# Factorization-machine kernel: squares weighted by quads of gathers instead of pairs and single gathers, and the results stored once by rows

## The chip, the cores and the metric

One core of one Trainium2 chip. The metric is device microseconds of one execution of the program. The five engines that the document speaks of are PE (TensorE; its weight loads are shown as PEld), DVE (VectorE), ACT (ScalarE), POOL (GpSimd) and SP (SyncE, used here only to issue DMAs). "STT" is short for the DVE instruction scalar_tensor_tensor.

## The reference

For each of 2048 samples, 32 fields each pick one row of 496 numbers out of their own table of 1250 rows, and the row is scaled by the sample's value for that field. The second-order term is half of (square of the sum over fields, minus the sum over fields of the squares); beside it stands one hidden layer with ReLU. Both are multiplied by one column of weights.

```python
gathered = table[idx] of every field        # (2048, 32, 496)
e  = gathered * xv[:, :, None]
s  = jnp.sum(e, axis=1)
qi = 0.5 * (s * s - jnp.sum(e * e, axis=1))  # (2048, 496)
h  = relu(xv @ W1 + b1)                      # (2048, 1024)
y  = concatenate([qi, h], axis=1) @ W2 + b2  # (2048, 1)
```

All is float32.

## The kernel before, in words

The work is cut into 16 blocks of 128 samples. One gather is one indirect DMA that brings 128 rows of 496 numbers (4 samples with 32 fields each) into the 128 partitions. Four gathers are a "quad" (16 samples), and a block has 8 quads: 512 gathers in all. The tile `gathered` holds 8 quads, a whole block; a quad's place is filled again for the next block.

The order of the work is written out by hand, one instruction stream for each engine, with semaphores between them:

- POOL (lines 122 to 136) issues the gathers, one instruction each. From the second block on it waits ahead of each quad until the same quad of the block before has been squared (`squared`, by ACT) and summed (`summed`, by PE). So POOL can be at most 8 quads ahead of the slower of the two. POOL reads the row numbers of a gather from `index_rows`, a tile in SBUF.
- ACT (lines 143 to 158) squares the gathered rows by pairs of gathers (line 151), from SBUF into the PSUM tile `squares`, which holds one quad. Ahead of each pair it waits for the pair's two DMAs and for DVE to have used the pair of the quad before. At the end of a block it waits for PE's sums of that block and squares them (line 157, `sum_squared`).
- PE (lines 171 to 197) adds the scaled rows of a quad by four matmuls with tiles of 32 columns (line 180; each shows as two weight loads and two matmuls in the trace). After quad 2 it does the hidden layer (line 193), and it sums the norms of the block before over fields (line 167).
- DVE (lines 250 to 292) takes each gather of a quad by itself: one STT (line 255) multiplies the squares (PSUM) by -0.5 and by the weights `w2_all` (SBUF), and its accumulator output gives the sum over the 496 numbers in `norms`. An accumulator read follows each STT in the trace. Around these stand the weights of the next block (line 220), the hidden layer's STT (line 267), and at a block's end the scaling of the norms (lines 272 and 277), the STT on `sum_squared` (line 284, both tensors in SBUF), the sum of the parts (line 289) and, two quads later, `finish` (line 228), which writes the block's column of `y`.
- SP (lines 111 to 114) stores each block's column `y[:, i]` as soon as it is there: 128 partitions with one number of 4 bytes each.

```python
for half in range(pairs):                                   # ACT, lines 145 to 152
    act.wait_ge(fetched[s][half], (i + 1) * pair_arrived)
    if i + s > 0:
        act.wait_ge(normed, (i * quads + s - 1) * GROUPS + pairs * (half + 1))
    nc.scalar.activation(squares[:, pair, 0:dim], gathered[:, s, pair], ACT.Square)
```

Of the kernel before, what the change touches and what calls it, by code (L numbers as in the profile page):

```python
# [5 lines left out]
ALU = mybir.AluOpType  # L6
# [4 lines left out]
P = 128  # L11
# [4 lines left out]
def fm_kernel(nc, index, value, value_t, emb, w1, b1, w2, b2, out):  # L16
# [11 lines left out]
    halves = hidden // 512  # L28
    pairs = 2
    pair_arrived = 16 * GROUPS // pairs  # L30
    assert per * quads == COLS and gathers == blocks * in_block and dim <= 512

    with ExitStack() as ctx:
# [20 lines left out]

        weighted = sb("weighted", [P, GROUPS + halves + 1, 512])
        w2_all = sb("w2_all", [P, dim + hidden])
# [24 lines left out]
        weights_ready = sem("weights_ready")  # L81
        fetched = [[sem(f"fetched{s}_{half}") for half in range(pairs)] for s in range(quads)]
        squared = sem("squared")
        normed = sem("normed")
        summed = sem("summed")
# [8 lines left out]
        partial_ready = sem("partial_ready")  # L94
        y_ready = sem("y_ready")
        stored = sem("stored")

        block = ctx.enter_context(nc.Block())

        @block.sync  # L100
        def _(sp):
            sp.dma_start(index_raw[:, 0:in_block], index[:, 0:in_block]).then_inc(first_loaded, 16)
            sp.dma_start(values[:, 0], value).then_inc(values_loaded, 16)
            sp.dma_start(index_raw[:, in_block:gathers], index[:, in_block:]
                         ).then_inc(index_loaded, 16)
            sp.dma_start(w2_all[:], w2.rearrange("n o -> o n").to_broadcast([P, dim + hidden])
                         ).then_inc(w2_loaded, 16)
            sp.dma_start(parts[:, 1 + halves:], b2.to_broadcast([P, 1])).then_inc(w2_loaded, 16)

            by_block = out.rearrange("(c p) o -> p (c o)", p=P)  # L110
            for i in range(blocks):
                sp.wait_ge(y_ready, i + 1)
                sp.dma_start(by_block[:, i:i + 1], y[:, i:i + 1]).then_inc(stored, 16)
            sp.wait_ge(stored, 16 * blocks)

        @block.gpsimd
        def _(pool):
            for b in range(per):
                nc.gpsimd.iota(first_row[b * fields:(b + 1) * fields, :], [[0, 1]], base=0,
                               channel_multiplier=vocab,  # L120
                               allow_small_or_imprecise_dtypes=True).then_inc(rows_known, 1)
            for i in range(blocks):
# [14 lines left out]

        @block.scalar
        def _(act):
# [3 lines left out]
            for i in range(blocks):  # L143
                for s in range(quads):
                    for half in range(pairs):
                        pair = slice(pairs * half, pairs * half + pairs)
                        act.wait_ge(fetched[s][half], (i + 1) * pair_arrived)
                        if i + s > 0:

                            act.wait_ge(normed, (i * quads + s - 1) * GROUPS + pairs * (half + 1))  # L150
                        nc.scalar.activation(squares[:, pair, 0:dim],  # L151
                                             gathered[:, s, pair], ACT.Square).then_inc(squared, 1)

# [7 lines left out]
        def _(pe):  # L161
# [9 lines left out]
            for i in range(blocks):  # L171
                pe.wait_ge(weights_ready, i + 1)
                for s in range(quads):
                    for half in range(pairs):
                        pe.wait_ge(fetched[s][half], (i + 1) * pair_arrived)
                    if s == 0 and i > 0:
# [10 lines left out]
                    if s == 2:  # L187
# [8 lines left out]
                        last.then_inc(hidden_ready, 1)  # L196
            sum_norms(blocks - 1)

        @block.vector
        def _(dve):  # L200
# [16 lines left out]
            def refill_weights(i):  # L217
# [6 lines left out]
                last.then_inc(weights_ready, 1)  # L224

            def finish(i):
                dve.wait_ge(norm_ready, i + 1)
# [16 lines left out]
            dve.wait_ge(index_loaded, 16)  # L244
            rows_of(slice(in_block, gathers))
            dve.wait_ge(w1_loaded, 48)
            nc.vector.memset(value_rows[fields:fields + 1, :], 1.0).then_inc(ones_ready, 1)  # L247
            dve.wait_ge(w2_loaded, 32)

            for i in range(blocks):  # L250
                for s in range(quads):
                    for j in range(GROUPS):
                        if j % pairs == 0:
                            dve.wait_ge(squared, (i * quads + s) * pairs + j // pairs + 1)
                        nc.vector.scalar_tensor_tensor(  # L255
                            weighted[:, j, 0:dim], squares[:, j, 0:dim], -0.5, w2_all[:, 0:dim],
                            ALU.mult, ALU.mult, accum_out=norms[:, s, j:j + 1]).then_inc(normed, 1)
                    if s == 1 and i > 0:
# [5 lines left out]
                    if s == 4:  # L264
                        dve.wait_ge(hidden_ready, i + 1)
                        for h in range(halves):
                            nc.vector.scalar_tensor_tensor(  # L267
                                weighted[:, GROUPS + h, :], hidden_ps[:, h, :], 0.0,
                                w2_all[:, dim + h * 512:dim + (h + 1) * 512], ALU.max, ALU.mult,
                                accum_out=parts[:, 1 + h:2 + h]).then_inc(hidden_used, 1)  # L270
                dve.wait_ge(normed, (i + 1) * in_block)
                nc.vector.tensor_tensor(  # L272
                    norms_scaled[:].rearrange("p s j -> p (s j)"),
                    norms[:].rearrange("p s j -> p (s j)"),
                    values[:, 1, i * in_block:(i + 1) * in_block], ALU.mult).then_inc(scaled, 1)
                dve.wait_ge(scaled, i + 1)
# [7 lines left out]
                nc.vector.scalar_tensor_tensor(  # L284
                    weighted[:, GROUPS + halves, 0:dim], sum_squared[:, 0:dim], 0.5, w2_all[:, 0:dim],
                    ALU.mult, ALU.mult, accum_out=parts[:, 0:1]).then_inc(sum_squared_used, 1)
# [4 lines left out]
            dve.wait_ge(partial_ready, blocks)  # L291
            finish(blocks - 1)

# [31 lines left out]
```

## Time and profile before

| what | value |
|---|---|
| median of 3 runs | 766.7 us (766.59 to 767.79) |
| time of the profiled execution | 767.93 us |
| its span, first to last instruction | 766.1 us |
| busy in the span: PE, DVE, ACT, POOL | 45%, 50%, 34%, 64% |
| mean granted TensorE clock | 0.655 of full speed |
| DMA: moved, mean rate | 132.08 MB, 172 GB/s |

The times of all rows are microseconds (the mean of one instruction in a group is in ns). In a timeline a row is: start, duration, engine, line, operation, output<-inputs, count, and in brackets how long the engine sat idle ahead of it and what ended that. "issue" there means that the engine waited for nothing that the profile shows.

### The profile page before, as it was taken

Reading aid. Unit: us, or ns where it says so; the run is one execution under the profiler, and the core shown is the slowest. Engines: PE = TensorE matmul, PEld = TensorE weight load, DVE = VectorE, ACT = ScalarE, POOL = GpSimd, SP = SyncE. Lnnn points to the kernel's source line nnn. Section 1 sums busy time; section 2 is a strip of 40 time slices with the busy share of each in tenths; the row PEclk is TensorE's granted clock in tenths of the full one; section 3 lists DMA queues with packets and bytes.
Section 4 is the critical chain, followed back from the end, with each engine's and each line's share of the span. In section 5 each row is a group of like instructions: output and inputs, shape, how many; then the busy total and the mean of one; then the engine's idle time right before and its main releaser. Section 6 shows DMA issues by size and latency. Waiting matters only on the chain.

```text
span 766.1 us, 4980 instructions
## 1 busy us (share of the span) xinstructions
PE 347.1 (45%) x1120; PEld 71.6 (9%) x1120; DVE 382.1 (50%) x1328; ACT 263.7 (34%) x273; POOL 486.7 (64%) x520
## 2 busy tenths in 40 slices
PE   1546344354354535435354354535445353364440
PEld 0101001010010101001010010101001010010100
DVE  6416437172743728255292643728255282643754
ACT  2315225052523415233162523415143151522542
POOL 6774757657575765757577575765757577575730
PEclk9999556566575756756566565855657556565765
DMA  7774958758677786957868577786857868678730
GB/s 222 203 202 125 204 145 136 250 158 144 206 202 142 201 161 183 170 177 201 168 178 158 186 204 143 200 152 189 182 163 200 167 178 188 156 205 138 201 109 0
DMA packets 35919, 132.08 MB, mean 172 GB/s; under 512 B 10865, under 2 KB 10993, under 8 KB 35858
## 3 DMA queue, kind: packets, MB, share of 16 engines
q0 software_dynamic: 32768, 130.06, 69.7%
q1 hardware_dynamic: 3024, 1.31, 0.7%
q10 hardware_dynamic: 98, 0.40, 0.2%
q8 instruction: 9, 0.15, 0.1%
q14 instruction: 20, 0.16, 0.1%
HBM read 131.72 MB, written 0.01 MB: 172 GB/s over the span
## 4 chain that ended last, share of the span: by engine, by line
DVE 37%; issue 36%; another core or an unknown queue 11%; ACT 7%; POOL 6%; DMA 1%; ACTq 0%; POOLq 0%; DVEq 0%
DVE weighted L255 31%; ACT squares L151 7%; POOL gathered L133 6%; DVE weighted L267 2%; DVE weights L220 1%; DVE weighted L284 1%; DMA gathered<-emb,index_rows 1%; DVE norms_scaled L272 0%; DMA index_raw<-index 0%; DVE partial L289 0%; DVE y L228 0%; ACTq L150 0%; DVE norms_spread L277 0%; ACT sum_squared L157 0%
## 5 line engine op out<-in xcount | busy, mean ns | idle before, releaser
L133 POOL DMA_INDIRECT gathered<-emb,index_rows x512 | 486.0, 949 | 248.5 <-issue 146.5
L180 PE MATMUL sum_ps<-gathered,weights 128*32 128x496 f32 x1024 | 308.0, 883 | 399.0 <-issue 366.4
L255 DVE SCALAR_TENSOR_TENSOR weighted<-squares,w_all 128x496 f32<-128x496 f32 x512 | 317.2, 671 | 268.4 <-issue 220.6
L151 ACT ACTIVATE squares<-gathered 128x992 f32<-128x992 f32 x256 | 255.8, 1001 | 488.2 <-remote 264.9
L180 PEld LDWEIGHTS sum_ps<-gathered,weights 128*32 128x32 f32 x1024 | 51.9, 137 | 621.2 <-issue 620.9
L255 DVE DVE_READ_ACCUMULATOR weighted<-squares,w_all 128x1 f32 x512 | 42.4, 83 | 22.4 <-issue 22.0
L220 DVE TENSOR_TENSOR weights<-values,own_row 128x16 f32<-128x16 f32 x128 | 15.9, 172 | 41.7 <-issue 41.3
L267 DVE SCALAR_TENSOR_TENSOR weighted<-hidden_ps,w_all 128x512 f32<-128x512 f32 x32 | 20.9, 687 | 31.2 <-remote 27.9
L193 PE MATMUL hidden_ps<-w_b,value_rows 33*128 33x512 f32 x64 | 34.0, 654 | 0.0
L193 PEld LDWEIGHTS hidden_ps<-w_b,value_rows 33*128 33x128 f32 x64 | 11.6, 202 | 27.4 <-issue 27.4
L167 PE MATMUL norm_ps<-ones,norms_spread 128*128 128x1 f32 x32 | 9.4, 363 | 9.8 <-DVE norms_spread L277 9.8
L167 PEld LDWEIGHTS norm_ps<-ones,norms_spread 128*128 128x128 f32 x32 | 8.0, 312 | 35.6 <-issue 22.5
L284 DVE SCALAR_TENSOR_TENSOR weighted<-sum_squared,w_all 128x496 f32<-128x496 f32 x16 | 10.7, 668 | 0.0
L157 ACT ACTIVATE sum_squared<-sum_ps 128x496 f32<-128x496 f32 x16 | 9.1, 567 | 0.0
L277 DVE TENSOR_TENSOR norms_spread<-norms_scaled,own_row 128x128 f32<-128x128 f32 x16 | 4.7, 292 | 0.5
L267 DVE DVE_READ_ACCUMULATOR weighted<-hidden_ps,w_all 128x1 f32 x32 | 2.7, 83 | 2.1 <-issue 2.1
L272 DVE TENSOR_TENSOR norms_scaled<-norms,values 128x32 f32<-128x32 f32 x16 | 3.3, 203 | 0.6
L228 DVE TENSOR_TENSOR y<-partial,norm_ps 128x1 f32<-128x1 f32 x16 | 2.4, 152 | 2.1 <-issue 2.0
L289 DVE TENSOR_REDUCE partial<-parts 128x1 f32<-128x4 f32 x16 | 2.5, 157 | 0.6
L151 ACT ACT_TABLE_LOAD x1 | 1.3, 1283 | 2.1 <-issue 2.1
L247 DVE MEMSET value_rows<- 1x2048 f32 x1 | 1.8, 1765 | 0.5 <-issue 0.5
L235 DVE MEMSET weights<- 128x2048 f32 x1 | 1.8, 1765 | 0.4 <-issue 0.4
(14 smaller groups left out, 5.8 us busy)
## 6 DMA issues: line engine op xcount, KB each, us to landing
gathered<-emb,index_rows POOLq DMA_INDIRECT x512
w_all<-w SPq DMA_DIRECT2D x1, 760.0 KB
values<-value SPq DMA_DIRECT2D x1, 256.0 KB, 2.9
value_rows<-value_t ACTq DMA_DIRECT2D x1, 256.0 KB
out<-y SPq DMA_DIRECT2D x16, 0.5 KB
index_raw<-index SPq DMA_DIRECT2D x1, 240.0 KB, 5.2
w_b<-w ACTq DMA_DIRECT2D x1, 128.0 KB
index_raw<-index SPq DMA_DIRECT2D x1, 16.0 KB, 2.6
```

What stands on the lines that cost most here:

```text
L133: nc.gpsimd.indirect_dma_start(out=gathered[:, s, j, :], out_offset=None, in_=emb, in_offset=bass.IndirectOffsetOnAxis(ap=index_rows[:, g: ...
L151: nc.scalar.activation(squares[:, pair, 0:dim], gathered[:, s, pair], ACT.Square).then_inc(squared, 1)
L157: nc.scalar.activation(sum_squared[:, 0:dim], sum_ps[:, 0:dim], ACT.Square).then_inc(sum_squared_ready, 1)
L167: nc.tensor.matmul(norm_ps[:, 0:1], norms_spread[:], ones[:], start=True, stop=True).then_inc(norm_ready, 1)
L180: last = nc.tensor.matmul(sum_ps[j * COLS:(j + 1) * COLS, 0:dim], weights[:, i % 2, s, j, :], gathered[:, s, j, :], start=(s == 0), stop=( ...
L193: last = nc.tensor.matmul(hidden_ps[:, h, :], value_rows[:, i * P:(i + 1) * P], w1_b1[:, h * 512:(h + 1) * 512], start=True, stop=True)
L220: last = nc.vector.tensor_tensor(weights[:, i % 2, s, :, s * per:(s + 1) * per], values[:, 0, at].unsqueeze(2).to_broadcast([P, GROUPS, per]),
L255: nc.vector.scalar_tensor_tensor(weighted[:, j, 0:dim], squares[:, j, 0:dim], -0.5, w2_all[:, 0:dim], ALU.mult, ALU.mult, accum_out=norms[ ...
L267: nc.vector.scalar_tensor_tensor(weighted[:, GROUPS + h, :], hidden_ps[:, h, :], 0.0, w2_all[:, dim + h * 512:dim + (h + 1) * 512], ALU.ma ...
L272: nc.vector.tensor_tensor(norms_scaled[:].rearrange("p s j -> p (s j)"), norms[:].rearrange("p s j -> p (s j)"), values[:, 1, i * in_block ...
L277: nc.vector.tensor_tensor(norms_spread[:], norms_scaled[:].rearrange("p s j -> p j s").unsqueeze(3).to_broadcast([P, GROUPS, quads, per]), ...
L284: nc.vector.scalar_tensor_tensor(weighted[:, GROUPS + halves, 0:dim], sum_squared[:, 0:dim], 0.5, w2_all[:, 0:dim], ALU.mult, ALU.mult, ac ...
```

## The change

The pairs go. Each quad has one semaphore for its four DMAs. ACT squares a whole quad with one instruction, into SBUF instead of PSUM; there are two such tiles, used in turn. DVE multiplies the whole quad by `w2_all` (read over again for each of the four gathers) with one tensor_tensor, in place, and sums it over the 496 numbers with one tensor_reduce that gives four norms; the factor -0.5 moves into the scaling of the norms. The per-block stores go: at the end PE turns `y` (128 by 16) with one matmul against an identity, DVE copies the 16 rows to SBUF, and SP stores them with one DMA. For the identity POOL makes one more iota and DVE one more comparison, both in the setup.

```diff
-        squares = psum("squares", [P, GROUPS, 512])
+        squares = sb("squares", [P, 2, GROUPS, dim])
+        column_less_row = sb("column_less_row", [P, P])
+        identity = sb("identity", [P, P])
+        y_rows = sb("y_rows", [blocks, P])
 # SP
-            for i in range(blocks):
-                sp.wait_ge(y_ready, i + 1)
-                sp.dma_start(by_block[:, i:i + 1], y[:, i:i + 1]).then_inc(stored, 16)
-            sp.wait_ge(stored, 16 * blocks)
+            sp.wait_ge(y_rows_ready, 1)
+            sp.dma_start(out.rearrange("(c p) o -> c (p o)", p=P), y_rows[:]).then_inc(stored, 16)
+            sp.wait_ge(stored, 16)
 # POOL
+            nc.gpsimd.iota(column_less_row[:], [[1, P]], base=0, channel_multiplier=-1, ...)
-                        pool.wait_ge(squared, ((i - 1) * quads + s + 1) * pairs)
+                        pool.wait_ge(squared, (i - 1) * quads + s + 1)
-                        ).then_inc(fetched[s][j // pairs], 16)
+                        ).then_inc(fetched[s], 16)
 # ACT
-                    for half in range(pairs):
...
+                    act.wait_ge(fetched[s], (i + 1) * quad_arrived)
+                    if i * quads + s > 1:
+                        act.wait_ge(normed, i * quads + s - 1)
+                    nc.scalar.activation(squares[:, s % 2], gathered[:, s], ACT.Square
+                                         ).then_inc(squared, 1)
 # PE
-                    for half in range(pairs):
-                        pe.wait_ge(fetched[s][half], (i + 1) * pair_arrived)
+                    pe.wait_ge(fetched[s], (i + 1) * quad_arrived)
+            pe.wait_ge(identity_ready, 1)
+            pe.wait_ge(y_ready, blocks)
+            nc.tensor.matmul(norm_ps[0:blocks, P:2 * P], y[:], identity[:], start=True, stop=True
+                             ).then_inc(y_turned, 1)
 # DVE
-                    for j in range(GROUPS):
-                        if j % pairs == 0:
-                            dve.wait_ge(squared, (i * quads + s) * pairs + j // pairs + 1)
-                        nc.vector.scalar_tensor_tensor(
-                            weighted[:, j, 0:dim], squares[:, j, 0:dim], -0.5, w2_all[:, 0:dim],
-                            ALU.mult, ALU.mult, accum_out=norms[:, s, j:j + 1]).then_inc(normed, 1)
+                dve.wait_ge(squared, i * quads + s + 1)
+                nc.vector.tensor_tensor(
+                    squares[:, s % 2], squares[:, s % 2],
+                    w2_all[:, 0:dim].unsqueeze(1).to_broadcast([P, GROUPS, dim]), ALU.mult
+                    ).then_inc(squares_weighted, 1)
+                dve.wait_ge(squares_weighted, i * quads + s + 1)
+                nc.vector.tensor_reduce(norms[:, s], squares[:, s % 2], mybir.AxisListType.X, ALU.add
+                                        ).then_inc(normed, 1)
+            dve.wait_ge(y_turned, 1)
+            nc.vector.tensor_copy(y_rows[:], norm_ps[0:blocks, P:2 * P]).then_inc(y_rows_ready, 1)
```

The scaling of the norms at a block's end becomes an STT with the factor -0.5, and the identity's comparison, `tensor_scalar(identity, column_less_row, 0.0, None, is_equal)`, stands in DVE's setup.

## Rows read from the trace of the kernel before

**Rows 1.** Page, busy time of each engine over the span
```profile
PE 347.1 (45%) x1120; PEld 71.6 (9%) x1120; DVE 382.1 (50%) x1328; ACT 263.7 (34%) x273; POOL 486.7 (64%) x520
```
**Rows 2.** Groups by line, whole span: busy, mean ns | idle ahead, what ended it
```profile
L133 POOL DMA_INDIRECT gathered<-emb,index_rows x512 | 486.0, 949 | 248.5 <-issue 146.5 <-remote 52.6 <-PE sum_ps L180 40.6
L255 DVE SCALAR_TENSOR_TENSOR weighted<-squares,w_all 128x496 f32<-128x496 f32 x512 | 317.2, 671 | 268.4 <-issue 220.6 <-ACT squares L151 47.7
L151 ACT ACTIVATE squares<-gathered 128x992 f32<-128x992 f32 x256 | 255.8, 1001 | 488.2 <-remote 264.9 <-issue 105.7 <-DVE weighted L255 97.6
```
**Rows 3.** Waits of POOL: total, times, longest
```profile
POOL gathered L133 <- remote: 52.6, 12, 7.8
POOL gathered L133 <- PE sum_ps L180: 40.6, 19, 6.2
```
**Rows 4.** Timeline, POOL around a stop between two gathers
```profile
310.74 0.95 POOL L133 DMA_INDIRECT gathered<-emb,index_rows  x1 [0.30 <-issue]
...
337.81 0.94 POOL L133 DMA_INDIRECT gathered<-emb,index_rows  x1 [6.13 <-remote]
```
**Rows 5.** PE's weight loads: timeline at 308, then the group of 310.5 to 332
```profile
308.14 0.16 PEld L180 LDWEIGHTS sum_ps<-gathered,weights 128*32 128x32 f32 x8 [0.76 <-issue]
...
L180 PEld LDWEIGHTS sum_ps<-gathered,weights 128*32 128x32 f32 x8 | 1.0, 122 | 20.1 <-issue 20.1
```
**Rows 6.** Timelines at 70, 486 and 718: a DVE product of two SBUF tensors beside POOL
```profile
70.66 0.67 DVE L284 SCALAR_TENSOR_TENSOR weighted<-sum_squared,w_all 128x496 f32<-128x496 f32 x1
71.18 0.97 POOL L133 DMA_INDIRECT gathered<-emb,index_rows  x1 [0.30 <-issue]
...
486.61 0.67 DVE L284 SCALAR_TENSOR_TENSOR weighted<-sum_squared,w_all 128x496 f32<-128x496 f32 x1
486.90 1.20 POOL L133 DMA_INDIRECT gathered<-emb,index_rows  x1 [0.30 <-issue]
...
718.35 0.67 DVE L284 SCALAR_TENSOR_TENSOR weighted<-sum_squared,w_all 128x496 f32<-128x496 f32 x1
718.75 1.09 POOL L133 DMA_INDIRECT gathered<-emb,index_rows  x1 [0.30 <-issue]
```
**Rows 7.** Groups by line: the nearest forms of the new instructions
```profile
L243 DVE TENSOR_TENSOR values<-values 128x512 f32<-128x512 f32 x1 | 0.7, 679 | 0.0
L220 DVE TENSOR_TENSOR weights<-values,own_row 128x16 f32<-128x16 f32 x128 | 15.9, 172 | 41.7 <-issue 41.3
L289 DVE TENSOR_REDUCE partial<-parts 128x1 f32<-128x4 f32 x16 | 2.5, 157 | 0.6
L235 DVE MEMSET weights<- 128x2048 f32 x1 | 1.8, 1765 | 0.4 <-issue 0.4
L157 ACT ACTIVATE sum_squared<-sum_ps 128x496 f32<-128x496 f32 x16 | 9.1, 567 | 0.0
```
**Rows 8.** Timeline at the start: first gather, then a pair's second gather and ACT
```profile
4.56 1.09 POOL L133 DMA_INDIRECT gathered<-emb,index_rows  x1 [3.03 <-DVE index_rows L214]
...
13.65 0.95 POOL L133 DMA_INDIRECT gathered<-emb,index_rows  x1 [0.30 <-issue]
...
17.28 1.00 ACT L151 ACTIVATE squares<-gathered 128x992 f32<-128x992 f32 x1 [1.50 <-DMA gathered<-emb,index_rows]
```
**Rows 9.** Timeline: a block's store; then a window, last columns PE clock, DMA share, GB/s
```profile
318.79 0.33 SPq L113 DMA_DIRECT2D out<-y  x1
...
324.00:328.00 4.00, 1.48 (x2) 0.13 (x1) 1.28 (x4) 1.00 (x1) 3.01 (x4) 0.50 0.51 38
```
**Rows 10.** The end: closing work; SP's wait for the last store; a 16 KB load's landing
```profile
754.75 0.19 DVE L272 TENSOR_TENSOR norms_scaled<-norms,values 128x32 f32<-128x32 f32 x1
...
756.09 0.16 DVE L228 TENSOR_TENSOR y<-partial,norm_ps 128x1 f32<-128x1 f32 x1
...
SPq L33 <- DMA out<-y: 9.1, 1, 9.1
...
index_raw<-index SPq DMA_DIRECT2D x1, 16.0 KB, 2.6
```

More of the change, by code:

```diff
@@ L28, in fm_kernel @@
     halves = hidden // 512
-    pairs = 2
-    pair_arrived = 16 * GROUPS // pairs
+    quad_arrived = 16 * GROUPS
     assert per * quads == COLS and gathers == blocks * in_block and dim <= 512
@@ L53, in fm_kernel @@
         gathered = sb("gathered", [P, quads, GROUPS, dim])
-        weighted = sb("weighted", [P, GROUPS + halves + 1, 512])
+        weighted = sb("weighted", [P, halves + 1, 512])
+        squares = sb("squares", [P, 2, GROUPS, dim])
         w2_all = sb("w2_all", [P, dim + hidden])
@@ L81, in fm_kernel @@
         weights_ready = sem("weights_ready")
-        fetched = [[sem(f"fetched{s}_{half}") for half in range(pairs)] for s in range(quads)]
+        fetched = [sem(f"fetched{s}") for s in range(quads)]
         squared = sem("squared")
+        squares_weighted = sem("squares_weighted")
         normed = sem("normed")
@@ L95, in fm_kernel @@
         y_ready = sem("y_ready")
+        identity_ready = sem("identity_ready")
+        y_turned = sem("y_turned")
+        y_rows_ready = sem("y_rows_ready")
         stored = sem("stored")
@@ L108, in _ @@
             sp.dma_start(parts[:, 1 + halves:], b2.to_broadcast([P, 1])).then_inc(w2_loaded, 16)
-            by_block = out.rearrange("(c p) o -> p (c o)", p=P)
-            for i in range(blocks):
-                sp.wait_ge(y_ready, i + 1)
-                sp.dma_start(by_block[:, i:i + 1], y[:, i:i + 1]).then_inc(stored, 16)
-            sp.wait_ge(stored, 16 * blocks)
+            sp.wait_ge(y_rows_ready, 1)
+            sp.dma_start(out.rearrange("(c p) o -> c (p o)", p=P), y_rows[:]).then_inc(stored, 16)
+            sp.wait_ge(stored, 16)
         @block.gpsimd
@@ L121, in _ @@
                                allow_small_or_imprecise_dtypes=True).then_inc(rows_known, 1)
+            pool.wait_ge(rows_known, per)
+            nc.gpsimd.iota(column_less_row[:], [[1, P]], base=0, channel_multiplier=-1,
+                           allow_small_or_imprecise_dtypes=True).then_inc(rows_known, 1)
             for i in range(blocks):
@@ L144, in _ @@
                 for s in range(quads):
-                    for half in range(pairs):
[L146 to L152, printed above, removed]
+                    act.wait_ge(fetched[s], (i + 1) * quad_arrived)
[3 more added lines that the diff above has]
+                                         ).then_inc(squared, 1)
                 act.wait_ge(summed, (i + 1) * quads)
@@ L224, in refill_weights, with weight_squares, sum_squares @@
                 last.then_inc(weights_ready, 1)
+            def weight_squares(i, s):
+                dve.wait_ge(squared, i * quads + s + 1)
[3 more added lines that the diff above has]
+                    ).then_inc(squares_weighted, 1)
+            def sum_squares(i, s):
+                dve.wait_ge(squares_weighted, i * quads + s + 1)
+                nc.vector.tensor_reduce(norms[:, s], squares[:, s % 2], mybir.AxisListType.X, ALU.add
+                                        ).then_inc(normed, 1)
             def finish(i):
@@ L245, in _ @@
             rows_of(slice(in_block, gathers))
+            dve.wait_ge(rows_known, per + 1)
+            nc.vector.tensor_scalar(identity[:], column_less_row[:], 0.0, None, ALU.is_equal
+                                    ).then_inc(identity_ready, 1)
             dve.wait_ge(w1_loaded, 48)
@@ L251, in _ @@
                 for s in range(quads):
-                    for j in range(GROUPS):
-                        if j % pairs == 0:
-                            dve.wait_ge(squared, (i * quads + s) * pairs + j // pairs + 1)
-                        nc.vector.scalar_tensor_tensor(
-                            weighted[:, j, 0:dim], squares[:, j, 0:dim], -0.5, w2_all[:, 0:dim],
-                            ALU.mult, ALU.mult, accum_out=norms[:, s, j:j + 1]).then_inc(normed, 1)
+                    weight_squares(i, s)
+                    sum_squares(i, s)
                     if s == 1 and i > 0:
@@ L267, in _ @@
                             nc.vector.scalar_tensor_tensor(
-                                weighted[:, GROUPS + h, :], hidden_ps[:, h, :], 0.0,
+                                weighted[:, h, :], hidden_ps[:, h, :], 0.0,
                                 w2_all[:, dim + h * 512:dim + (h + 1) * 512], ALU.max, ALU.mult,
                                 accum_out=parts[:, 1 + h:2 + h]).then_inc(hidden_used, 1)
-                dve.wait_ge(normed, (i + 1) * in_block)
-                nc.vector.tensor_tensor(
+                dve.wait_ge(normed, (i + 1) * quads)
+                nc.vector.scalar_tensor_tensor(
                     norms_scaled[:].rearrange("p s j -> p (s j)"),
-                    norms[:].rearrange("p s j -> p (s j)"),
-                    values[:, 1, i * in_block:(i + 1) * in_block], ALU.mult).then_inc(scaled, 1)
+                    norms[:].rearrange("p s j -> p (s j)"), -0.5,
+                    values[:, 1, i * in_block:(i + 1) * in_block], ALU.mult, ALU.mult
+                    ).then_inc(scaled, 1)
                 dve.wait_ge(scaled, i + 1)
@@ L284, in _ @@
                 nc.vector.scalar_tensor_tensor(
-                    weighted[:, GROUPS + halves, 0:dim], sum_squared[:, 0:dim], 0.5, w2_all[:, 0:dim],
+                    weighted[:, halves, 0:dim], sum_squared[:, 0:dim], 0.5, w2_all[:, 0:dim],
                     ALU.mult, ALU.mult, accum_out=parts[:, 0:1]).then_inc(sum_squared_used, 1)
```

## The prediction, made before the changed kernel ran

> **What bounds the kernel now.** I began with the page. No engine is near full: POOL is the busiest with 64% [rows 1]. The groups by line show why that share misleads. Each of the 512 gathers takes POOL 0.95 us, and 0.30 us more pass before the next one starts [rows 2, 4], so a gather costs POOL 1.25 us even where nothing holds it: 512 x 1.25 = 640 us of the 766.1 us span. Then the waits: beyond those short gaps POOL stops for 52.6 + 40.6 = 93 us [rows 3], in about 15 stops like the one of 6.1 us at 337.81 [rows 4]. The first gather starts at 4.56 us [rows 8]. That leaves 766.1 - 4.6 - 640 - 93 = 28 us for the end, after POOL's last turn. So the bound is POOL's stream of gathers, and anything that makes one gather longer is paid 512 times with no cover.
>
> What makes the stops? POOL waits for PE's sums of the quad eight places back. PE loads the eight weight sets of a quad within 0.2 us at 308 us, but in the stretch from 310.5 to 332 it needs 21.5 us for as many, and nearly all of its idle time there is "issue" [rows 5]: it waits for nothing that the profile shows. Then POOL runs eight quads ahead and stops. I call these stretches slow spells; their cause is not in the trace, only that they end soon after POOL has stopped.
>
> **The change part by part.**
>
> *The product.* One tensor_tensor of 1984 elements takes the place of the multiplying half of four STTs. From 16 to 512 elements the tensor_tensor grows from 172 to 679 ns [rows 7], 1.02 ns an element, so 679 + 1472 x 1.02 = 2.18 us. *The sum* is one tensor_reduce; the only row has 4 elements and 157 ns. With the same slope it takes 2.18 us; from below, a memset of 2048 elements takes 1.77 us [rows 7]. I take 2.2. Together 4.4 us a quad, where four STTs took about 4 x 0.67 = 2.7 us. Eight quads are 35 us, and all other DVE work is at most (382.1 - 317.2) / 16 = 4 us a block [rows 1, 2]: 39 us, just under the 40 us that POOL needs for a block. DVE alone would not be the bound.
>
> *What the product does to POOL* is the term that decides. Before, an STT on a quad had one operand in PSUM; the new product reads both from SBUF. The kernel has such an instruction already, once a block: the STT of line 284, 0.67 us long. Eleven gathers of the trace start under it, the first at 71.18 and the last at 718.75 [rows 6]. They start 0.52, 0.29 and 0.40 us after their STT and take 0.97, 1.20 and 1.09 us, that is 0.02, 0.25 and 0.14 longer than the usual 0.95. 0.54 is the STT's 0.67 less 0.13; so the product of 2.18 us keeps POOL out for about 2.05 us. POOL starts a gather every 1.25 us, so one always falls under it, 0 to 1.25 us after the product began, and is held for 2.05 to 0.80 us. The phase depends on latencies that I can't fix to 0.3 us, so I take the middle, 1.43 us a quad: 128 x 1.43 = **183 us** on POOL, with the ends 128 x 0.80 = 102 and 128 x 2.05 = 262. It is paid in full, since POOL bounds.
>
> The Trainium skill's page SBUF — State Buffer, section Who interferes with whom, has the rule: a DVE instruction with two SBUF inputs contends with a GpSimd instruction that reads SBUF, one fully blocking the other; the rows agree. The same section says that a probe saw tensor_tensor not stall DMA, because descriptor generation needs the write interface (marked as inferred); by that the 183 us would be nothing, which is the second rival.
>
> *ACT.* 496 elements take 0.57 us and 992 take 1.00 [rows 2, 7]; on that slope 1984 take 1.87. One such instruction a quad instead of 2 x 1.00, far under POOL's pace. It now starts after the fourth gather, but two tiles let it run ahead of DVE. What it delays is `squared`, on which POOL waits only eight quads later: nothing.
>
> *PE* loses one wait a quad; its loads and matmuls stay. *The setup's* iota falls into POOL's wait before 4.56 us, and the comparison into DVE's before its first squares: nothing, and without that cover under 1 us.
>
> *The stores.* Fifteen of sixteen go. After the one issued at 318.79 the DMA rate falls to 38 GB/s for four microseconds, against 172 over the span [rows 9]. PE was in a slow spell then and could not have used the data, so I count no gain in the middle. Nothing else is queued on SP. At the end, the last store of 128 x 4 bytes is waited for 9.1 us [rows 10]; the new one has 16 rows of 512 bytes. Between the 2.6 us of a 16 KB load [rows 10] and 9.1 I take 3, nearest to the load because the pieces are long. The turning matmul and the copy add about 0.8 us.
>
> *The slow spells.* POOL's own slowing spreads the gathers and the instructions of all engines; DVE issues 2 instead of 8 records a quad, ACT 1 instead of 2, PE as many as before. What this does to the spells no row shows: between nothing gone (93 us of stops remain) and all gone. In some 46 us from stop to stop (15 in the span), 6 are the stop and some 21 the spell [rows 4, 5]; so POOL runs about 19 us at full pace before a spell sets in, and 6 us without POOL end it. What builds up is then little more than what drains away, and a pace lower by 1.43 / 6.43 = 22% should keep it from building up: an inference, not a row. I take all gone.
>
> **The sum.** 4.6 + 640 + 183 = 827.6 is the end of POOL's last turn, so the last gather starts at 826.3. From a gather's start to ACT 3.6 us [rows 8] (829.9), ACT 1.9 and DVE 4.4 (836.2), the block's closing work up to the result 1.5 [rows 10] (837.7), turning and copy 0.8, store 3, closing 0.3: span 841.8. The profiled execution took 1.8 us more than its span, and 1.2 us more than the median of the runs: 841.8 + 1.8 - 1.2 = 842.4; I round up to **845** for a rest of the spells.
>
> **The rivals.**
> - *The holding comes, and the slow spells stay.* For: PE's own instructions are nearly as many, and a spell gives PE one quad in 21 us, far slower than POOL's new pace as well. Against: the lower pace. Stops of 6 us, once in about nine quads, are 14 x 6 = 84, less the products that then run while POOL stands anyway (14 x 1.4 = 20): 845 + 64, about **910** (870 to 930).
> - *The holding doesn't come (faster).* The place is the gather's read of its row numbers while the product runs; the price falls from 1.43 us a quad to nothing. Without spells the sum is 845 - 183, about **662**; with all of today's stops about 760, since DVE then works off its last quads at 4.4 instead of 2.7 us. I put 720 between them. The holding decides from 0.82 us a quad: (766.7 - 662) / 128 = 0.82; under it the change is faster, over it slower. Against: the eleven held gathers. For: they lie under STTs of 496 elements, and no tensor_tensor of 1984 is in the trace.
> - *The holding falls partly into stops that POOL has anyway*, or its phase settles near the lower end: 770 to 812.
>
> **How the numbers follow.** Forecast 0.64, spells stay 0.22, no holding 0.10, partial 0.04. The forecast's own range is 812 to 872 (1.2 to 1.65 us a quad, since the phase wanders and the mean of 128 seldom lies at an end). Taking in most of the first rival the range is 808 to 915. A measurement here tells 0.2% (1.5 us) from no change. Faster is the second rival without its slow edge, 0.09; the same 0.02; slower 0.89.
>
> **What would show it.** The mean of a gather at line 133 should rise from 949 to about 1300 ns, with single gathers of 1.7 to 3.0 us, one in each quad, each ending soon after a product; the product and the sum at 2.2 us each; ACT at 1.9; no windows under 100 GB/s in the middle; POOL's stops beyond the 0.30 gaps close to zero, or 60 to 85 us if the spells stay. The end after POOL's last turn should be near 14 us instead of 28. A mean of 950 ns at line 133 would show the forecast wrong at its main step; a product much under 2 us, its size.

## The result and the profile after

The changed kernel takes 831.7 us (median of nine runs, 829.1 to 833.5) where the kernel before takes 766.7 beside it on the same chip: a ratio of 1.0839, with an interval of 1.0811 to 1.0867. It is slower, by 65 us. The prediction was 845 us in a range from 808 to 915, with "slower" at 0.89. The profiled execution took 831.25 us, its span 829.5.

First the page of the kernel after, busy time of each engine. Against [rows 1], DVE and POOL have risen by 244 and 170 us, ACT and PE have not:

```profile
PE 308.5 (37%) x1122; PEld 53.0 (6%) x1122; DVE 626.4 (76%) x562; ACT 248.3 (30%) x145; POOL 656.9 (79%) x521
```

The groups by line of the kernel after (busy us and mean ns of one, then the idle time ahead and what ended it) answer to [rows 2]:

```profile
L143 POOL DMA_INDIRECT gathered<-emb,index_rows x512 | 656.0, 1281 | 158.5 <-issue 155.7 <-DVE index_rows L225 2.8
L240 DVE TENSOR_TENSOR squares<-squares,w_all 128x1984 f32<-128x1984 f32 x128 | 284.8, 2225 | 189.7 <-ACT squares L159 189.4
L248 DVE TENSOR_REDUCE norms<-squares 128x4 f32<-128x1984 f32 x128 | 284.2, 2220 | 4.4
L159 ACT ACTIVATE squares<-gathered 128x1984 f32<-128x1984 f32 x128 | 237.7, 1857 | 569.0 <-DMA gathered<-emb,index_rows 569.0
```

One number decides: the mean gather has gone from 949 to 1281 ns, and nothing in a gather's work has changed. DVE's 626 us look like a bound, but DVE still waits 189 us for ACT, and ACT waits 569 us for gathers to land: everything downstream waits for POOL.

The waits of the kernel after, in total, times and longest, answer to [rows 3]:

```profile
POOL gathered L143 <- issue: 155.7, 511, 0.3
POOL gathered L143 <- DVE index_rows L225: 2.8, 1, 2.8
```

The 93 us in which POOL waited for buffers (90 beyond the 0.305 us gaps) are gone. There are 511 gaps of at most 0.3 us and the wait at the start, no stop in between.

The timeline of the kernel after, DVE's product beside the gather that started under it, three times (start, duration):

```profile
299.63 2.23 DVE L240 TENSOR_TENSOR squares<-squares,w_all 128x1984 f32<-128x1984 f32 x1 [1.59 <-ACT squares L159]
300.69 1.99 POOL L143 DMA_INDIRECT gathered<-emb,index_rows  x1 [0.30 <-issue]
...
305.05 2.23 DVE L240 TENSOR_TENSOR squares<-squares,w_all 128x1984 f32<-128x1984 f32 x1 [0.94 <-ACT squares L159]
305.48 2.61 POOL L143 DMA_INDIRECT gathered<-emb,index_rows  x1 [0.30 <-issue]
...
317.97 2.22 DVE L240 TENSOR_TENSOR squares<-squares,w_all 128x1984 f32<-128x1984 f32 x1
318.08 2.92 POOL L143 DMA_INDIRECT gathered<-emb,index_rows  x1 [0.30 <-issue]
```

Do the sum of [rows 6] again. The gathers start 1.06, 0.43 and 0.11 us after their product and are 1.04, 1.66 and 1.97 us longer than 0.95. The two numbers add up to 2.10, 2.09 and 2.08. A gather that starts under the product is let go 2.1 us after the product began, whenever it started itself; that is the product's 2.225 less 0.13, the same 0.13 as under the STT. Over the whole trace 127 of the 128 products hold a gather, and what the gathers take beyond 0.946 us adds up to 172 us, or 1.34 us a quad.

The end of the kernel after, from the last gather on:

```profile
813.82 2.53 POOL L143 DMA_INDIRECT gathered<-emb,index_rows  x1 [0.30 <-issue]
...
826.45 0.16 DVE L253 TENSOR_TENSOR y<-partial,norm_ps 128x1 f32<-128x1 f32 x1
826.75 0.59 PE L207 MATMUL norm_ps<-identity,y 128*16 128x128 f32 x2 [0.48 <-DVE y L253]
827.37 0.28 DVE L319 COPY y_rows<-norm_ps 16x128 f32<-16x128 f32 x1 [0.77 <-PE norm_ps L207]
827.68 0.36 SPq L120 DMA_DIRECT2D out<-y_rows  x1
```

From the last gather's start to the end of the span are 15.7 us. Before, the last gather started at 735.1 and the span ended 31.0 us later. So the account is short: POOL's last turn comes 78.7 us later, the end after it is 15.3 us shorter, and the span is 63.4 us longer. The 78.7 us are 168 us more of holds up to that start (172 less 1.6 in the last gather itself and the 2 that the kernel before had) less the 90 us of stops that went.

### The profile page after: what moved, and what is told of

Same layout as the page of the kernel before. It is cut to its first block, busy times and chain, and to the rows that moved or that the text cites. A ratio compares the mean times of both kernels' runs of the same rounds, so it can differ in the third digit from the quotient of the medians.

```text
span 829.5 us, 3821 instructions
## 1 busy us (share of the span) xinstructions
PE 308.5 (37%) x1122; PEld 53.0 (6%) x1122; DVE 626.4 (76%) x562; ACT 248.3 (30%) x145; POOL 656.9 (79%) x521
## 4 chain that ended last, share of the span: by engine, by line
POOL 79%; issue 19%; DMA 1%; DVE 1%; POOLq 1%; ACT 0%; PE 0%; DVEq 0%
POOL gathered L143 79%; DMA gathered<-emb,index_rows 1%; DMA index_raw<-index 0%; DVE squares L240 0%; DVE norms L248 0%; POOLq L32 0%; POOLq L140 0%; ACT squares L159 0%; DVE weighted L309 0%; PE norm_ps L207 0%; DVE index_rows L225 0%; DVE y_rows L319 0%; DVE index_wrap L222 0%; DVE norms_scaled L296 0%; DVE index_wrap L220 0%
## 5 line engine op out<-in xcount | busy, mean ns | idle before, releaser
L143 POOL DMA_INDIRECT gathered<-emb,index_rows x512 | 656.0, 1281 | 158.5 <-issue 155.7
L187 PE MATMUL sum_ps<-gathered,weights 128*32 128x496 f32 x1024 | 240.7, 1033 | 513.3 <-DMA gathered<-emb,index_rows 513.3
L240 DVE TENSOR_TENSOR squares<-squares,w_all 128x1984 f32<-128x1984 f32 x128 | 284.8, 2225 | 189.7 <-ACT squares L159 189.4
L159 ACT ACTIVATE squares<-gathered 128x1984 f32<-128x1984 f32 x128 | 237.7, 1857 | 569.0 <-DMA gathered<-emb,index_rows 569.0
L248 DVE TENSOR_REDUCE norms<-squares 128x4 f32<-128x1984 f32 x128 | 284.2, 2220 | 4.4
L187 PEld LDWEIGHTS sum_ps<-gathered,weights 128*32 128x32 f32 x1024 | 26.2, 140 | 700.0 <-DMA gathered<-emb,index_rows 592.3
L200 PE MATMUL hidden_ps<-w_b,value_rows 33*128 33x512 f32 x64 | 60.5, 1097 | 0.0
L200 PEld LDWEIGHTS hidden_ps<-w_b,value_rows 33*128 33x128 f32 x64 | 18.6, 321 | 42.4 <-issue 42.4
L231 DVE TENSOR_TENSOR weights<-values,own_row 128x16 f32<-128x16 f32 x128 | 12.2, 169 | 0.0
L296 DVE SCALAR_TENSOR_TENSOR norms_scaled<-norms,values 128x32 f32<-128x32 f32 x16 | 3.1, 192 | 0.5
```

Source lines behind the costliest of these rows:

```text
L143: nc.gpsimd.indirect_dma_start(out=gathered[:, s, j, :], out_offset=None, in_=emb, in_offset=bass.IndirectOffsetOnAxis(ap=index_rows[:, g: ...
L159: nc.scalar.activation(squares[:, s % 2], gathered[:, s], ACT.Square).then_inc(squared, 1)
L187: last = nc.tensor.matmul(sum_ps[j * COLS:(j + 1) * COLS, 0:dim], weights[:, i % 2, s, j, :], gathered[:, s, j, :], start=(s == 0), stop=( ...
L200: last = nc.tensor.matmul(hidden_ps[:, h, :], value_rows[:, i * P:(i + 1) * P], w1_b1[:, h * 512:(h + 1) * 512], start=True, stop=True)
L231: last = nc.vector.tensor_tensor(weights[:, i % 2, s, :, s * per:(s + 1) * per], values[:, 0, at].unsqueeze(2).to_broadcast([P, GROUPS, per]),
L240: nc.vector.tensor_tensor(squares[:, s % 2], squares[:, s % 2], w2_all[:, 0:dim].unsqueeze(1).to_broadcast([P, GROUPS, dim]), ALU.mult).th ...
```

## The experiments

My theory was the prediction's: the product keeps POOL from starting a gather, and the stops go because POOL is slower. The rivals were that DVE's longer work, or the fewer and larger instructions, had done one or the other. Each run is compared with the kernel before on the same chip (763 to 767 us).

**Squares back in PSUM.** The changed kernel, except that the product now has one operand in PSUM. Its result goes to an SBUF tile of its own, and the squares have one buffer again, so ACT waits until the product of the quad before is done:

```
-        squares = sb("squares", [P, 2, GROUPS, dim])
+        products = sb("products", [P, 2, GROUPS, dim])
+        squares = psum("squares", [P, GROUPS, 512])
...
-                    squares[:, s % 2], squares[:, s % 2],
+                    products[:, s % 2], squares[:, :, 0:dim],
```

> Leaves nothing out. Theory (the product's two SBUF operands hold POOL at a gather's start): with the squares back in PSUM the product has one SBUF operand, the hold of 172 us in all is gone, a gather's mean is 949 to 960 ns again. What the time is then depends on the slow spells: 660 us if fewer instructions keep them away, 735 to 765 us if only POOL's slower pace did. Rival (DVE's 4.4 us a quad, not the hold, sets the pace): the mean of a gather stays near 1280 ns or POOL stops instead, and the time stays at 825 to 835 us.

Measured: 762.4 us, ratio 0.9943 (0.9914 to 0.9973). Its groups by line:

```profile
L144 POOL DMA_INDIRECT gathered<-emb,index_rows x512 | 486.5, 950 | 242.3 <-issue 146.4 <-remote 83.8 <-PE sum_ps L188 4.7
L241 DVE TENSOR_TENSOR products<-squares,w_all 128x1984 f32<-128x1984 f32 x128 | 283.7, 2217 | 11.0 <-ACT squares L160 7.6 <-issue 3.3
```

The product is as long as before (2217 ns), the gather is back at 950, and with that POOL's stops are back too ("remote" 83.8). That shows the holding and its place, and takes away two rivals: DVE's 4.4 us a quad aren't the bound, and fewer, larger instructions of DVE and ACT don't end the stops.

**w2 in PSUM.** Here the squares stay in SBUF and the product goes back over them; only the other operand moves:

```
+            step(nc.vector.tensor_copy(w2_ps[:, 0:dim], w2_all[:, 0:dim]))
...
-                    w2_all[:, 0:dim].unsqueeze(1).to_broadcast([P, GROUPS, dim]), ALU.mult
+                    w2_ps[:, 0:dim].unsqueeze(1).to_broadcast([P, GROUPS, dim]), ALU.mult
```

> The changed kernel with w2 copied once into a PSUM tile, and the product reading it there; squares stay in SBUF in two buffers, and the product goes back over them. Theory: POOL is held only while both operands of a DVE instruction come from SBUF, so one of them in PSUM is enough: gathers of 0.95 us again, no holds, POOL back at 40 us a block, and with that the stops: 750 to 765 us. Rival: it is the product's writing of 1984 columns over SBUF, or only the squares' reads, that count: the holds stay and the run takes 825 to 840 us.

Measured: 762.8 us, ratio 0.9939 (0.9905 to 0.9973). From its groups by line:

```profile
L144 POOL DMA_INDIRECT gathered<-emb,index_rows x512 | 486.0, 949 | 243.3 <-issue 152.6 <-remote 81.7 <-PE sum_ps L188 5.8
```

No holds, though the product writes its 1984 columns over SBUF as in the changed kernel. So it is neither the writing nor the squares' reads by themselves: POOL is held while *both* operands come from SBUF. One copy and one changed operand give back all that the change lost.

**The product in four instructions.**

```
+                for j in range(GROUPS):
+                    nc.vector.tensor_tensor(
+                        squares[:, s % 2, j], squares[:, s % 2, j], w2_all[:, 0:dim], ALU.mult
+                        ).then_inc(squares_weighted, 1)
```

> The changed kernel with the product of a quad in four instructions of 496 columns. Theory: a held gather is let go when the instruction that holds it has read its last input, so a gather waits at most about 0.55 us at a time and some 0.3 to 0.6 us a quad are lost instead of 1.34; the last gather starts near 690 to 720 us and the run takes 705 to 735 us if POOL's stops stay away at that pace, up to 90 us more if they return. Rival: the four products follow each other so closely that POOL stays held through all of them; then held gathers last over 1.8 us, the sum of the holds stays near 172 us and the run takes 825 to 845 us.

Measured: 766.9 us (ten executions from 755.7 to 772.6), ratio 0.9990 (0.9941 to 1.0038). The trace is of the fastest of them. Its timeline, four products in one row and the gathers under them:

```profile
307.50 2.42 DVE L241 TENSOR_TENSOR squares<-squares,w_all 128x496 f32<-128x496 f32 x4
...
307.71 1.28 POOL L143 DMA_INDIRECT gathered<-emb,index_rows  x1 [0.30 <-issue]
309.29 1.45 POOL L143 DMA_INDIRECT gathered<-emb,index_rows  x1 [0.30 <-issue]
```

Though the four products follow each other without a gap, a gather slips in between two of them: it is 0.33 and 0.50 us too long here, and of 208 held gathers 204 lose at most 0.52 us. So the hold belongs to one instruction and ends with it. But often two gathers a quad are held (208 in 128 quads); the holds add up to 91 us where I had counted 38 to 77. Stops add only 5 us here, so it is by the holds that the time missed the 705 to 735.

**One store at the end, alone.** The kernel before with the turning matmul, the copy and the single store of the change:

```
-            by_block = out.rearrange("(c p) o -> p (c o)", p=P)
-            for i in range(blocks):
-                sp.wait_ge(y_ready, i + 1)
-                sp.dma_start(by_block[:, i:i + 1], y[:, i:i + 1]).then_inc(stored, 16)
+            sp.wait_ge(y_rows_ready, 1)
+            sp.dma_start(out.rearrange("(c p) o -> c (p o)", p=P), y_rows[:]).then_inc(stored, 16)
```

> The kernel before with the one store at the end alone. Theory (the stores matter only at the end): SP's wait falls from 9.1 to 1.0 us, turning and copy add 1, the stops of POOL stay near 92 us: 757 to 761 us. Rival (the stores' stalls of the DMA feed the stops of POOL): the stops shrink too, 690 to 745 us.

Measured: 758.2 us, ratio 0.9916 (0.9892 to 0.9940), as the theory had it. The stops are as before (68.6 + 24.5 us in its waits) and the last gather starts at 735.0, as before; the end after it is 22.7 us instead of 31.0. In the kernel before, the stores inside the run cost nothing; the last one did.

**The changed kernel with the stores by block.** The same lines, put back the other way:

> The changed kernel with a store for each block again, as before. Theory: the late gathers are covered by the 8 quads that POOL may be ahead, only the end pays: 836 to 842 us. Rival (each store delays the gathers by some 5 us, and POOL with them): 15 x 5 = 75 us more, about 905 us.

Measured: 856.5 us, ratio 1.1200 (1.1165 to 1.1235): a miss. From its groups by line:

```profile
L145 POOL DMA_INDIRECT gathered<-emb,index_rows x512 | 674.1, 1317 | 158.3 <-issue 155.1 <-DVE index_rows L223 2.6 <-PE sum_ps L189 0.3
```

6.5 us of the 25 lie at the end (22.2 us after the last gather's start, not 15.7), as expected. The other 18 are in the gathers: 512 x (1317 - 1281) ns. POOL has no more stops than without the stores, so what grew is the holds, 190 us instead of 172. The held gathers start 0.60 us after their product on average, where in the changed kernel it is 0.75; 127 x 0.15 makes up the 18 us. So with the stores the phase between products and gathers is another; why, I can't show.

**The kernel before, POOL slowed.** All its instructions and stores stay; POOL gets one more instruction a quad:

```
+                        if j == 2:
+                            pool.wait_ge(idled, i * quads + s)
+                            nc.gpsimd.iota(scratch[:], [[1, 1500]], base=0, channel_multiplier=0,
+                                           allow_small_or_imprecise_dtypes=True).then_inc(idled, 1)
```

> The kernel before with an iota of about 1.4 us on POOL in each quad, so POOL has the changed kernel's pace with the instructions of before. Leaves nothing out. If the slower pace alone removes the slow spells: no stops of POOL, 4.6 + 640 + 183 + 17 = about 845 us. If the fewer instructions removed them: stops of 60 to 90 us remain, 905 to 935 us.

Measured: 827.7 us, ratio 1.0812 (1.0783 to 1.0842). Its waits:

```profile
POOL gathered L139 <- issue: 120.9, 457, 0.3
POOL gathered L139 <- ACT squares L157: 16.4, 54, 0.3
```

No stop over 0.3 us. POOL's slower pace by itself ends the slow spells, with every small instruction of the kernel before still there. The run stayed under the 845 mainly because the iota delays the next gather by 1.26 us and not by 1.43.

**How slow must POOL be?** If a little were enough, a kernel faster than both would follow. The same iota with 300 and 700 columns, on the kernel with one store, and with 300 on the one with squares in PSUM:

> The kernel before with one store at the end, and an iota of 300 columns on POOL ahead of the third gather of each quad, worth by the 1500-column one about 0.26 us a quad or 33 us in all. If the stops come with POOL's full pace and a small slowing is enough, the stops (92 us) go and the run takes 695 to 705 us, below both kernels. If they need the engines' work to fall by as much as in the changed kernel (1.27 us a quad), they stay: 770 to 795 us.

> The same with an iota of 700 columns, about 0.59 us a quad or 76 us in all. If the stops go at this pace: 735 to 750 us. If they stay in full: 825 to 840 us. Between: the pace at which they go lies near this one.

> Whole quads with the squares in PSUM (no held gathers), one store at the end, and the iota of 300 columns on POOL in each quad, about 33 us in all. If the small slowing is enough to keep the stops away (86 us without it): 690 to 710 us. If not: 780 to 800 us.

Measured: 756.0 us (0.9887, interval 0.9825 to 0.9950), 757.2 us (0.9893, 0.9858 to 0.9929) and 763.9 us (0.9983, 0.9943 to 1.0022). Neither side came out: the stops shrank by as much as the iota added. The waits on PE and on "remote" of the one with 700 columns:

```profile
POOL gathered L147 <- remote: 12.5, 8, 3.1
POOL gathered L147 <- PE sum_ps L194: 8.3, 7, 2.9
```

This made me form another theory: there is a floor. I put POOL's own time for a block of 32 gathers (mean gather and 0.305 us of gap, and what the iota adds between two) beside the time that a block took (from the first gather's start to the last, over 511, times 32). Each row is from one profiled execution, up to 11 us off its kernel's median:

```
kernel                                    POOL's own   a block took   (us)
before, half the rows (below)                 38.7         45.8
before, half of each row (below)              40.2         45.4
before                                        40.1         45.7
before, one store                             40.1         45.7
quads, squares in PSUM                        40.2         45.4
quads, w2 in PSUM                             40.1         45.4
before, one store, iota of 300                42.3         46.1
quads, squares in PSUM, iota of 300           42.4         45.4
before, one store, iota of 700                45.1         46.1
quads, product in four                        45.7         46.0
before, iota of 1500                          50.4         50.3
changed kernel                                50.8         50.7
changed kernel, stores by block               51.9         51.8
```

In these kernels, under 45 to 46 us a block nothing that POOL does matters, and over it all of it does. The stops are what is left between POOL's own time and the floor.

**What is the floor made of?** Three tries. More semaphore updates, on the engine that is idle (SP), in the changed kernel:

```
+            for k in range(blocks * quads):
+                sp.wait_ge(summed, k + 1)
+                for n in range(30):
+                    sp.sem_inc(extra, 1)
```

> The changed kernel, and SP, which is idle there, adds 30 increments of an unused semaphore after every quad of PE (3840 in all; the kernel's own are about 557 a block, 512 of them the gathers' sixteen each). Theory: what slows the kernels at about 46 us a block is a limit on semaphore updates, some 12.5 a us by the kernels with stops (582 in 46.0 us); then a block of 1037 updates needs about 83 us, or at the least the stops come back, and the run takes over 900 us. Rival: it is the gathers' own rate (rows or bytes), and the updates of other engines are only late because of it; then nothing changes: 828 to 836 us.

Half of each row, and half the rows, in the kernel before with one store:

```
-                            out=gathered[:, s, j, :], out_offset=None, in_=emb,
+                            out=gathered[:, s, j, 0:dim // 2], out_offset=None, in_=half_emb,
```

> The kernel before with one store at the end, and gathers of half rows (248 columns of the table seen as twice as many rows; the other half of the tile is set to zero once and the arithmetic runs at full width, so the sums are of other numbers). As many gathers, rows and increments, half the bytes. If the limit of 46 us a block is one of bytes moved, the stops go and the block takes POOL's 40 us: 665 to 680 us. If it is one of counts (gathers, rows, semaphore updates), the stops stay and the run takes 750 to 765 us.

```
-                            out=gathered[:, s, j, :], out_offset=None, in_=emb,
-                            in_offset=bass.IndirectOffsetOnAxis(ap=index_rows[:, g:g + 1], axis=0),
+                            out=gathered[0:64, s, j, :], out_offset=None, in_=emb,
+                            in_offset=bass.IndirectOffsetOnAxis(ap=index_rows[0:64, g:g + 1], axis=0),
```

> The kernel before with one store at the end, each gather fetching only the rows of partitions 0 to 63 (the other 64 partitions of the tile are set to zero once, so half the rows are left out of the sums). As many gathers and increments, half the rows and bytes. If a gather on POOL stays near 0.95 us and what limits a block to 46 us is the number of gathers or of their increments, the stops stay: 745 to 765 us. If it is the number of rows, the stops go and the run takes 665 to 680 us, or less if POOL's gathers shorten too (at 0.6 us each about 490 us).

Measured: 832.2 us for the first (1.0903, 1.0793 to 1.1014), where the theory wanted over 900: 3840 more updates cost nothing that shows. The added ones are 240 a block, so a block has 557 + 240 = 797 updates, not 1037; at 12.5 a us it would need 64 us, and it took 50.7 us. So a limit of 12.5 a us, whoever makes the updates, falls. A limit on the gathers' own arrival updates was not tried. The other two took 752.6 us (0.9860, 0.9758 to 0.9963) and 763.7 us (0.9964, 0.9938 to 0.9991). The page of the one with half of each row, its DMA packets:

```profile
DMA packets 25455, 67.06 MB, mean 89 GB/s; under 512 B 8577, under 2 KB 8721, under 8 KB 25394
```

67 MB go where the kernel before moves 132, and the stops stay (83.2 + 10.2 us in its waits). In the one with half the rows a gather is even shorter on POOL, and POOL stops the more:

```profile
L141 POOL DMA_INDIRECT gathered<-emb,index_rows x512 | 463.3, 905 | 271.6 <-issue 148.5 <-remote 60.9 <-ACT squares L160 32.9
```

So the floor is not bytes, not rows, not the number of DVE's and ACT's instructions, and not updates issued by an idle engine. What all these kernels share are 512 gathers with their sixteen arrival updates each, PE's 1024 matmuls and the chain at a block's end. Which of them sets 45 to 46 us stays open: fewer gathers, or fewer updates a gather, were not tried.

**Better than both** are the kernels before with one store, by about 1%: 0.9916 as it is, 0.9887 and 0.9893 with a little iota, which the intervals don't tell apart. The whole-quad product with w2 in PSUM comes to 0.9939.

## Why the prediction was right, point by point

*The bound.* "POOL's stream of gathers" with 640 us of work and 93 us of stops (90 without the short gaps that the rows of the waits take in) was read rightly for what makes the kernel after slow, and too simply for the kernel before. "Anything that makes one gather longer is paid 512 times with no cover" fails: the first 5.6 us a block (45.7 - 40.1), or 0.7 us a quad, are covered by the stops. The product in four instructions shows it: 91 us of holds, and a ratio of 0.9990.

*The hold* is right in its place and mechanism, shown by taking one operand out of SBUF in either of two ways. Its window was given as 2.05 us and is 2.1; its cost as 1.43 us a quad, the middle of the phase, and is 1.34. So 183 us should have been 172, and this is most of what separates 842 from 832. That the middle came so near is partly luck: the product was put 0.05 us short, and the gathers start on average 0.75 us after it and not 0.62, two errors of opposite sign; with the stores by block the same product holds for 1.48 us a quad. The trace agrees with the rule of the Trainium skill's page SBUF — State Buffer, section Who interferes with whom: two SBUF inputs of DVE contend with a GpSimd instruction that reads SBUF. Where the section infers that descriptor generation isn't stalled by tensor_tensor, since it needs the write interface, these runs differ: 127 of 128 products held a gather, and with w2 in PSUM, where the product still writes to SBUF, the mean gather is back at 949 ns.

*Product and sum* were put at 2.2 us each and took 2.23 and 2.22; ACT at 1.87 took 1.86.

*The slow spells* were "all gone: an inference". They are gone, and the slowed kernel shows that the pace alone does it. The reason that I gave, something that builds up at full pace and drains when POOL rests, fits a floor of 45.7 us: POOL's 40.1 outrun it, the new 50.8 don't. What builds up is not shown. The 2.6 us added "for a rest of the spells" were not there.

*The store* was 3 us, from 2.6 to 9.1; from its issue at 827.68 to the end of the span are 1.8. Turning and copy were put at 0.8 without a row and took 1.1. That the stores in the middle are worth nothing holds for the kernel before alone: put back into the changed kernel, they cost 18 us through the holds. *The end* after the last gather's start was 15.5 and is 15.7, of which 1.6 is that gather's own hold, which the sum had left out here; the agreement is luck, since without it the end is 14.1.

*The rivals.* "The holding doesn't come" was put at 720, between 662 and 760. Both kernels in which it doesn't come took 762 to 763, so the step that failed there is the 662 us without spells: the spells return with the pace. And the break-even, 0.82 us a quad, was worked out from that 662; by the floor it is about (45.7 - 40.1) / 8 = 0.70.

## What to carry to other kernels

A DVE instruction with both operands in SBUF holds up the start of GpSimd's indirect gathers until it is nearly done, so on a gather-bound kernel its length is a price that DVE's own busy time doesn't show; put one operand in PSUM. Cut in four, the instruction held for half as long here (91 us instead of 172). Before a delay of the bounding engine is counted in full, or a gain promised from taking one away, look for stops on that engine: here a delay was free until the stops were used up, and removing one brought them back. A store of one value a partition is worth turning into rows when it is the last thing the kernel waits for: about 8 us here.

## What I had not expected of the hardware

- **A floor of 45 to 46 us** for a block of 32 gathers, under very different work (the table), with its cause open.
- **Slow spells don't all look alike.** In the kernel before, nearly all of [rows 5] lies within one quad: the code waits for the quad's gathers once (lines 174 and 175), ahead of its four matmuls, and from 314.73 to 334.21 the quad's eight weight loads follow each other at 2 to 3.5 us with no semaphore between them. Three of them from the timeline:

```profile
317.38 0.13 PEld L180 LDWEIGHTS sum_ps<-gathered,weights 128*32 128x32 f32 x1 [2.54 <-issue]
320.18 0.13 PEld L180 LDWEIGHTS sum_ps<-gathered,weights 128*32 128x32 f32 x1 [2.67 <-issue]
322.29 0.12 PEld L180 LDWEIGHTS sum_ps<-gathered,weights 128*32 128x32 f32 x1 [1.98 <-issue]
```

  So this is no wait for a late update; what keeps PE from its next load is not in the trace. Over the whole trace 107 such pauses of more than 1 us inside a quad add up to 267 us. The changed and the slowed kernel have none. The kernel with one store and an iota of 300 has three, though it is at the floor too; there the idle time stands elsewhere, for one on DVE at a block's end:

```profile
392.38 0.67 DVE L276 SCALAR_TENSOR_TENSOR weighted<-squares,w_all 128x496 f32<-128x496 f32 x1
392.98 0.08 DVE L276 DVE_READ_ACCUMULATOR weighted<-squares,w_all 128x1 f32 x1
400.49 0.19 DVE L293 TENSOR_TENSOR norms_scaled<-norms,values 128x32 f32<-128x32 f32 x1 [7.43 <-issue]
```

  Line 293 waits for nothing but DVE's own products, the last of which ended 7.4 us earlier. The groups by line of the same kernel have 108.3 us of such idle time over 16 blocks, where the same step of the kernel before (line 272) has 0.6:

```profile
L293 DVE TENSOR_TENSOR norms_scaled<-norms,values 128x32 f32<-128x32 f32 x16 | 3.1, 192 | 108.3 <-remote 93.4 <-issue 14.9
L272 DVE TENSOR_TENSOR norms_scaled<-norms,values 128x32 f32<-128x32 f32 x16 | 3.3, 203 | 0.6
```

  In the changed kernel (line 296) it is 0.5. Whether DVE sees its own update late there, or is held up like PE, the trace doesn't tell.
- **The store.** The 16 rows of 512 bytes landed 1.4 us after their issue, and SP waited 1.0 us for them, where it waited 9.1 for the 128 x 4 bytes [rows 10]. The landing, in the changed kernel:

```profile
out<-y_rows SPq DMA_DIRECT2D x1, 8.0 KB, 1.4
```

- **TensorE's clock doesn't set the slow pace, and doesn't begin a spell.** The changed kernel kept the full clock of 2.4 GHz, and the slowed kernel before was granted 0.573 of it on average, with times of 831.7 and 827.7 us. The changed kernel with the stores by block was granted 1.000 in one execution and 0.563 in another, which took 855.4 and 856.1 us. The cores' view of the changed kernel, and of the slowed one:

```profile
core 0: 829.5 us, clock 1.000
```

```profile
core 0: 825.8 us, clock 0.573
```

  In the kernel before, PE's loads thin out from 310.5 us on [rows 5], while the clock is still at or near its upper level; it falls to 0.50, the level of 1.2 GHz, after that. Two windows of the view of [rows 9]:

```profile
308.00:312.00 4.00, 2.46 (x16) 0.55 (x16) 1.34 (x5) 1.00 (x1) 2.84 (x4) 1.00 0.77 212
312.00:316.00 4.00, 0.92 (x3) 0.11 (x1) 1.28 (x4) 1.00 (x1) 3.09 (x4) 0.91 0.73 198
```

  The kernels whose POOL outruns the floor were granted 0.62 to 0.68 in every execution, so whether the clock has a part in the floor itself is not shown.
